# Gate logits of a mixture-of-experts stage taken in strips, one semaphore for each shared weight, and the last sums in another order

**Profile.** How to read it: one execution, slowest core, us unless ns; L and a number is a source line. 1 busy time by engine, 2 the same in 40 slices (tenths; PEclk the granted TensorE clock), 3 DMA queues, 4 the chain that set the end, 5 groups by cost and what they waited for, 6 DMA issues and landing times. The chain is left out here.

```text
span 1037.4 us, 23434 instructions
## 1 busy us (share of the span) xinstructions
PE 978.7 (94%) x9050; PEld 812.7 (78%) x9050; DVE 763.7 (74%) x1946; ACT 567.0 (55%) x1454; POOL 240.2 (23%) x214
## 2 busy tenths in 40 slices
PE   5988999999999999999999777899999999999996
PEld 4977878887888888788878547878878888888773
DVE  6899999999999999999999963886422222222488
ACT  1698697889779887978897921110002222222000
POOL 2022313212231222222122310476701111111000
PEclk9999999999999999999999988999999999999998
DMA  9752654464565356445634808735269999964686
GB/s 316 284 184 87 235 190 175 173 245 138 179 221 212 139 187 245 160 171 205 232 144 165 265 15 325 271 143 189 67 235 326 365 350 356 359 213 160 228 350 243
DMA packets 91705, 226.86 MB, mean 219 GB/s; under 512 B 12738, under 2 KB 29198, under 8 KB 81098
## 3 DMA queue, kind: packets, MB, share of 16 engines
q1 hardware_dynamic: 83056, 211.66, 56.6%
q0 software_dynamic: 7680, 13.31, 3.4%
q10 hardware_dynamic: 858, 0.40, 0.1%
HBM read 174.81 MB, written 62.65 MB: 229 GB/s over the span
## 5 line engine op out<-in xcount | busy, mean ns | idle before, releaser
L599 ACT ACTIVATE L<-L,cum_s 128x128 f32<-128x128 f32 x1024 | 310.6, 392 | 9.6 <-DMA L<-cum_rows 9.4
L1105 PE MATMUL bank<-xnT,win 128*128 128x131 f32 (+1 forms) x2304 | 274.6, 278 | 1.1 <-DVE cvx L765 1.1
L1105 PEld LDWEIGHTS bank<-xnT,win 128*128 128x128 f32 x2304 | 267.3, 193 | 6.3 <-issue 6.3
L609 ACT ACTIVATE L<-L 128x2048 f32<-128x2048 f32 x64 | 121.8, 1903 | 0.1
L1245 PE MATMUL bank<-wout,y 128*128 128x512 f32 x256 | 117.2, 601 | 1.9 <-DVE y L911 1.9
L759 DVE SCALAR_TENSOR_TENSOR cvx<-bank,hw,cvx 128x128 f32<-128x128 f32 x384 | 112.6, 345 | 5.1
L1918 DVE SCALAR_TENSOR_TENSOR tg<-tg,bank 128x256 f32<-128x256 f32 x32 | 13.5, 421 | 136.5 <-ACT tg L1693 136.5
L793 DVE TENSOR_TENSOR L<-L,cbm 128x2048 f32<-128x2048 f32 x48 | 110.2, 2297 | 2.8 <-ACT L L609 2.8
L515 POOL TENSOR_TENSOR L<-L,cbm 128x2048 f32<-128x2048 f32 x16 | 74.1, 4632 | 99.2 <-ACT L L609 99.2
L1245 PEld LDWEIGHTS bank<-wout,y 128*128 128x128 f32 x256 | 47.7, 192 | 54.8 <-issue 52.5
L1201 PE MATMUL bank<-L,xd 128*32 128x128 f32 x2048 | 81.2, 277 | 0.0
(11 more groups left out here) (251 smaller groups left out, 1564.9 us busy)
## 6 DMA issues: line engine op xcount, KB each, us to landing
L<-cum_rows SPq DMA_DIRECT2D x64, 1024.0 KB, 6.5
made_rows<-zeros SPq DMA_DIRECT2D x16, 1024.0 KB, 6.4
w1s<-in_L_ffn_w SPq DMA_DIRECT2D x32, 512.0 KB, 4.7
w3s<-in_L_ffn_w SPq DMA_DIRECT2D x32, 512.0 KB, 6.7
w2s<-in_L_ffn_w SPq DMA_DIRECT2D x32, 512.0 KB, 7.4
w1s<-made_rows SPq DMA_DIRECT2D x16, 1024.0 KB, 7.1
slot_rows<-zeros SPq DMA_DIRECT2D x16, 520.0 KB, 3.9
win<-slot_rows SPq DMA_DIRECT2D x32, 260.0 KB, 5.6
```

Source lines behind the costliest of these rows:

```text
L599: ins = nc.scalar.activation(row, row, ACT.Relu, scale=-1.0, bias=cum_s[:, n % 2, q * PH + h:q * PH + h + 1])
L609: nc.scalar.activation(L[:, q, :, :], L[:, q, :, :], ACT.Exp, scale=-1.0).then_inc(l_rd[q], 1)
L1105: ins = nc.tensor.matmul(into[:, t * wide:(t + 1) * wide], win[:, k, c0 + t * P:c0 + (t + 1) * P], xnT[:, n % 2, k, HALO - halo:HALO + P], ...
```

**Starting point.**

| what | before |
|---|---|
| median of 3 runs (lowest to highest) | 1038.92 us (1038.02 to 1042.76) |
| the profiled execution: its time, its span | 1039.78 us, 1037.4 us |
| PE, busy | 978.7 us (94%) |
| DVE, busy | 763.7 us (74%) |
| ACT, busy | 567.0 us (55%) |
| POOL, busy | 240.2 us (23%) |
| mean granted clock of TensorE | 0.978 |
| PE busy, PEclk, DMA share from 626 to 640 us | 9.21 of 14 us, 0.75, 0.98 |
| PE busy, PEclk, DMA share from 1020 to 1030 us | 5.20 of 10 us, 0.78, 0.87 |

**Task.**

```python
scores = sigmoid(x @ gate_w.T)                 # x: layernormed, 2048 x 512, 32 experts
sc = scores + gate_bias
# the best 2 of 4 groups of experts, then the best 4 experts of these
topk_w = scores[topk_idx] / sum * 2.0
# each expert takes at most 128 tokens, in order; the rest of its tokens are dropped
ob = (silu(buf @ w1) * (buf @ w3)) @ w2        # per expert, 128 x 512
routed = sum_k topk_w[k] * ob[expert_k, slot_k]
shared = (silu(x @ shared_gate) * (x @ shared_up)) @ shared_down
out = x2 + routed + shared                     # x2: the state-space block's output
```

**Change tried.** The logits of a chunk were four accumulated products with the chunk's activations as the stationary operand. Now the four parts k are separate products with the 32 gate columns as the stationary operand, each to its own strip of 32 partitions of the bank; ScalarE copies the bank of a batch, and four further products with a 128x32 stack of identities (`stack`) add the strips and turn them back. `sh_ld` becomes `su_ld` and `sd_ld`, and `sd` is loaded one batch of rows later. On TensorE the logits and sums of the first batch, and `gate(1)`, stand ahead of `up(0)`; `down_expert(31)` stands ahead of `up(10)`. At the end a late chunk's down product is added to its row by itself (`add_late`) before the four weighted rows, and chunks are combined singly or in pairs in another order.

```diff
-ORDER = [0, 1, 2, 3, 10, 4, 5, 11, 6, 7, 12, 8, 13, 9, 14, 15]
+ORDER = [0, 1, 2, 3, 10, 4, 5, 11, 6, 7, 12, 8, 9, 13, 14, 15]
...
             load_batch(1)
-            sp.dma_start(su[:, :, :], shared_up.rearrange("(p k) f -> p k f", k=KH)).then_inc(sh_ld, 16)
-            sp.dma_start(sd[:, :, :], shared_down.rearrange("(k p) f -> p k f", p=P)).then_inc(sh_ld, 16)
+            sp.dma_start(su[:, :, :], shared_up.rearrange("(p k) f -> p k f", k=KH)).then_inc(su_ld, 16)
             load_batch(2)
+            sp.dma_start(sd[:, :, :], shared_down.rearrange("(k p) f -> p k f", p=P)).then_inc(sd_ld, 16)
...
+            def take_parts(b):
+                on.wait_ge(part_ps, b + 1)
+                on.wait_ge(lg_ps, b)
+                nc.scalar.activation(parts[:, :], bank[6][:, :], ACT.Copy).then_inc(part_rd, 1)
...
             take_xnT(3)
+            take_parts(0)
+            take_xnT(4)
             tanh_logits(0)
-            take_xnT(4)
...
+            def add_late(c):
+
+                i = ORDER.index(c)
+                on.wait_ge(base_ld[i // 4], 16 * 4)
+                on.wait_ge(dn_ps, c + 1)
+                nc.vector.tensor_tensor(base_row(i), bank[down_bank(c)][:, :], base_row(i), ALU.add).then_inc(late_rd, 1)
...
             gated(10)
-            combine(0, 1)
+            combine(0)
+            combine(1)
             gated(11)
+            add_late(10)
             combine(2, 3)
+            combine(4)
             gated(12)
-            combine(4, 5)
+            add_late(11)
+            combine(5, 6)
+            combine(7)
             gated(13)
-            combine(6, 7)
+            add_late(12)
+            combine(8, 9)
+            combine(10)
             gated(14)
-            combine(8, 9)
-            combine(10, 11)
+            add_late(13)
+            combine(11, 12)
             gated(15)
-            combine(12, 13)
+            add_late(14)
+            combine(13)
+            add_late(15)
             combine(14, 15)
...
             def logits(c):
...
                 for k in range(KH):
-                    ins = nc.tensor.matmul(bank[6][:, j * EXPERTS:(j + 1) * EXPERTS], xnT(c)[:, k, :], gwT[:, k, :],
-                                           start=(k == 0), stop=(k == KH - 1))
+                    ins = nc.tensor.matmul(bank[6][k * EXPERTS:(k + 1) * EXPERTS, j * P:(j + 1) * P], gwT[:, k, :],
+                                           xnT(c)[:, k, :], start=True, stop=True)
                 if j == BATCH - 1:
-                    ins.then_inc(lg_ps, 1)
+                    ins.then_inc(part_ps, 1)
+
+            def add_parts(b):
+
+                on.wait_ge(part_rd, b + 1)
+                wait_set()
+                for j in range(BATCH):
+                    ins = nc.tensor.matmul(bank[6][:, j * EXPERTS:(j + 1) * EXPERTS], parts[:, j * P:(j + 1) * P],
+                                           stack[:, :], start=True, stop=True)
+                ins.then_inc(lg_ps, 1)
...
             def up(c):
-                on.wait_ge(sh_ld, 32)
+                on.wait_ge(su_ld, 16)
...
             def down(c):
+                on.wait_ge(sd_ld, 16)
...
                 else:
-                    on.wait_ge(comb_rd, ORDER.index(c - 2) + 1)
+                    on.wait_ge(late_rd, c - 1 - EARLY)
...
             gate(0)
+            turn_xn(3)
             logits(2)
-            turn_xn(3)
-            up(0)
+            gate(1)
             logits(3)
             turn_xn(4)
-            gate(1)
+            add_parts(0)
+            up(0)
             logits(4)
...
             turn_xn(8)
+            add_parts(1)
             up(2)
...
             logits(15)
+            down(4)
+            add_parts(3)
             up(5)
-            down(4)
...
             gate(EARLY)
+            down_expert(EXPERTS - 1)
             up(EARLY)
-            down_expert(EXPERTS - 1)
```

More of the change, by code:

```diff
@@ L1311, in early_turns @@
                     for k in range(KH):
-                        nc.tensor.matmul(bank[6][:, c * EXPERTS:(c + 1) * EXPERTS], early.xnT[:, c, k, :],
-                                         early.gwT()[:, k, :], start=(k == 0), stop=(k == KH - 1))
+                        nc.tensor.matmul(bank[6][k * EXPERTS:(k + 1) * EXPERTS, c * P:(c + 1) * P],
+                                         early.gwT()[:, k, :], early.xnT[:, c, k, :], start=True, stop=True)
             def early_gate():
@@ L1350, in moe_stage @@
         low = sb("low", [P, GROUPS, GROUPS])
+        stack = sb("stack", [P, EXPERTS])
         spare_i = sb("spare_i", [P, 1], I32)
@@ L1402, in moe_stage @@
         ae = tg[:, 1, F:2 * F]
+        parts = w2s[:, NBUF // 2].rearrange("p a f -> p (a f)")[:, 0:BATCH * P]
         def hTe(e):
@@ L1440, in got @@
             return w1s[:, 2 * (i % 4):2 * (i % 4) + 2].rearrange("p a k f -> p (a k f)")
-        sh_ld = sem("sh_ld"); dest_rd = sem("dest_rd")
+        su_ld = sem("su_ld"); sd_ld = sem("sd_ld"); dest_rd = sem("dest_rd")
         x_ld = sems("mx_ld", BATCHES); bx_ld = sems("bx_ld", 4); bx_st = sems("bx_st", 4)
@@ L1448, in moe_stage @@
         v_set = sem("v_set"); v_own = sem("mv_own"); g_own = sem("mg_own")
-        xnT_ps = sem("m_xnT_ps"); lg_ps = sem("lg_ps"); cnt_ps = sem("cnt_ps"); g_ps = sem("g_ps"); gu_ps = sem("gu_ps")
+        xnT_ps = sem("m_xnT_ps"); part_ps = sem("part_ps"); part_rd = sem("part_rd"); late_rd = sem("late_rd"); lg_ps = sem("lg_ps"); cnt_ps = sem("cnt_ps"); g_ps = sem("g_ps"); gu_ps = sem("gu_ps")
         dn_ps = sem("dn_ps"); xeT_ps = sem("xeT_ps"); gue_ps = sem("gue_ps"); dne_ps = sem("dne_ps")
@@ L1660, in _ @@
             tanh_gate(2)
+            take_parts(1)
+            take_xnT(8)
             tanh_logits(1)
-            take_xnT(8)
             take_xnT(9)
@@ L1666, in _ @@
             take_xnT(11)
+            take_parts(2)
             tanh_logits(2)
@@ L1672, in _ @@
             take_xnT(15)
+            take_parts(3)
             tanh_logits(3)
@@ L1727, in normed @@
                 on.wait_ge(rstd_rd, b)
-                on.wait_ge(v_set, 12)
+                on.wait_ge(v_set, 13)
                 for c in range(BATCH * b, BATCH * b + BATCH):
@@ L1844, in add_down @@
                     .then_inc(pre_rd, 1)
+            nc.vector.tensor_reduce(stack[:, :], ident[:, :].rearrange("p (k e) -> p e k", e=EXPERTS), AX.X, ALU.add)\
+                .then_inc(v_set, 1)
             nc.vector.tensor_copy(tri[:, :], tri_f[:, :]).then_inc(v_set, 1)
@@ L1858, in _ @@
             nc.vector.tensor_copy(rowno[:, :], rowno_i[:, :]).then_inc(v_set, 1)
-            dve.wait_ge(v_set, 17)
+            dve.wait_ge(v_set, 18)
             nc.vector.memset(goes_on[:, :, 0:1], 0.0).then_inc(v_set, 1)
-            dve.wait_ge(v_set, 18)
+            dve.wait_ge(v_set, 19)
             spread_of(1)
@@ L1931, in combine @@
                     on.wait_ge(got_ld[i % 4], 16 * (i // 4 + 1))
+                    if ORDER[i] >= EARLY:
+                        on.wait_ge(late_rd, ORDER[i] - EARLY + 1)
                 for k in range(TOPK):
                     for i in rows:
-                        c, mine = ORDER[i], base_row(i)
                         if k > 0:
                             own.until(at[i])
-                        ins = nc.vector.scalar_tensor_tensor(out=mine, in0=got(i)[:, k * HID:(k + 1) * HID],
-                                                             scalar=wk[:, c, k:k + 1], in1=mine, op0=ALU.mult, op1=ALU.add)
+                        ins = nc.vector.scalar_tensor_tensor(out=base_row(i), in0=got(i)[:, k * HID:(k + 1) * HID],
+                                                             scalar=wk[:, ORDER[i], k:k + 1], in1=base_row(i),
+                                                             op0=ALU.mult, op1=ALU.add)
                         if k < TOPK - 1:
                             at[i] = own.mark(ins)
-                        elif c < EARLY:
+                        else:
                             ins.then_inc(comb_rd, 1)
[L1943 to L1946, removed]
             gated(10)
-            combine(0, 1)
+            combine(0)
+            combine(1)
             gated(11)
+            add_late(10)
             combine(2, 3)
+            combine(4)
             gated(12)
-            combine(4, 5)
+            add_late(11)
+            combine(5, 6)
+            combine(7)
             gated(13)
-            combine(6, 7)
+            add_late(12)
+            combine(8, 9)
+            combine(10)
             gated(14)
-            combine(8, 9)
-            combine(10, 11)
+            add_late(13)
+            combine(11, 12)
             gated(15)
-            combine(12, 13)
+            add_late(14)
+            combine(13)
+            add_late(15)
             combine(14, 15)
@@ L2005, in wait_set @@
             def wait_set():
-                on.wait_ge(v_set, 18)
+                on.wait_ge(v_set, 19)
             def half(bank_no, w, c):
@@ L2075, in _ @@
             down(2)
```

(1 more changed line is left out.)

**Effect.** Change in run time: -1.1%.

The change makes the kernel faster, by 7.6 to 11 us of 1039. The first comparison gave 1030.67 us (median of 5 runs) against 1041.39 us for the kernel before, a ratio of 0.9892 (95% interval 0.9843 to 0.9941), 11 us. Timed again beside the experiments, the same kernel gave 1032.33 us and 0.9927 (0.9899 to 0.9955), 7.6 us.

A forecast was written before the change was run, and what follows sets the result against it. The prediction took TensorE to be busy throughout between the mixture stage's two ends and its queue to set the end. Front and end gave 1038.9 - 7 - 7 = 1025 us, 1019 to 1031 in 8 of 10 cases.

The forecast's parts named there:

- the end: From `down_expert(31)` to the last store: earlier read-back, earlier sums and a shorter wait of the last `down`, 7 us less.
- the front: Start of the mixture stage: `gate(1)` fills the gap, logits no longer stand behind `up(0)`; 7 to 8 us less.
- That part of the forecast: At the kernel's end, `down_expert(31)` without `up(10)` ahead of it starts 3.6 us earlier; the read-back waits for its store.
- one read-back would start the sums: At the kernel's end, VectorE begins its sums after one read-back instead of two, perhaps 6 us earlier.
- the last `down` would lose its wait of 4.80 us: At the kernel's end, the last `down`, waiting only for the single add, would follow its predecessor; before, it ran 6.14 us.
- TensorE's queue would set it: At the kernel's end, TensorE's queue sets the finish: last `down` about 1021 less the front's gain, then add, sums (5.4), store.
- the strips, counted as a gain of 1 us: Routing logits: about 0.7 us less per chunk, less about 1 us a batch for sums; counted 1 us from about 701.
- Its first step: Mixture stage's start: TensorE some 7 us earlier after `gate(1)` and `up(0)` are both done, routing 6 us earlier.
- its way to be slower: Copy and sums lengthen each batch's routing, last scatters hold the first expert, read-backs leave the end: about 1045 us; slower 0.03.
- the experts pass a lead on: Between the mixture stage's two ends TensorE is busy without waits, so the front's gain should pass on to the end.

**Why the prediction was right, and where it was not.**

The forecast was 1025 us, 14 us less, half of it from the start of the mixture stage and half from the kernel's end. The first comparison gave 1030.67 us, 11 us less; the second 1032.33 us, 7.6 less. The direction held. The first figure lies at the edge of the stated 1019 to 1031 us and the second just outside, so that the range held is in part luck: the size was too large.

**The main cause is the end.** The last expert's down product now runs ahead of `up(10)`, so the rows that the last sums read back are stored and loaded 3.6 us earlier. With the front as changed and the old sums, this one swap made the difference between 2.0 and 5.9 us of gain, and between 83.1 and 79.5 us from `gate(10)` to the end; with the new sums, between 3.9 and 7.6 us of gain. The gains may hold part of a difference of 2.8 us that the traces show in the front, ahead of the swap; the 3.6 us from `gate(10)` on do not. That part of the forecast, 3.6 us earlier, was right to a tenth.

**The new order of the sums may add to it; that is not shown.** The forecast was that one read-back would start the sums, some 6 us earlier in all, and that the last `down` would lose its wait of 4.80 us and take less than 6.14. The changed kernel's first sum started 6.0 us earlier, counted from `gate(10)`, and its last `down` waited 0.80 us and took 3.70. The whole end came out at 75.9 us in one profile and 77.2 in another, against 83.0: 7.1 and 5.9 us, with 7 forecast. Put back alone, the old sums took 1.7 us of the gain (5.9 instead of 7.6); with `up(10)` first, old and new sums gave 2.0 and 3.9 us. Both point one way, but the intervals overlap, and in the traces of the second pair the end is longer with the new sums (84.4 against 83.1 us).

**The step that failed on the end: that TensorE's queue would set it.** In the changed kernel it failed by little: the last `down` was added 0.9 us before the read-back that the last sums needed, in the second profile 2.3 us. The chain that ended last is read-back, sums, read-back, sums; 46% of its last 77 us is waiting for loads. Four buffers, freed by sums, leave each load of 1 MB only as much time as the next sums take, and the loads in the chains of all these kernels, after the first four, took 5.3 to 9.3 us. The gain went with them: where the end's part ran alone, one load took 8.88 us, the last `down` again stood 4.37 us idle and took 6.41, and the gain was 3.1 us; with every tile 128 bytes further on the load took 5.35 us and the gain was 5.8.

**The term that was mis-sized: the front, 7 to 8 us forecast, and in it the strips, counted as a gain of 1 us.** With the front alone changed the kernel took 2.0 us less; in the traces with this front its stretch, from the stage's first turn to the first expert's products, is 2.2 to 5.1 us shorter. Its first step came as forecast: `up(0)` no longer waits 4.79 us, TensorE is 7.2 us earlier after `gate(1)` and `up(0)`, the first choice of experts 6.7 us earlier. With the old logits the 7 us were kept: added to the end's part alone, the front's other edits made this stretch 6.9 us shorter (138.56 against 145.41) and the kernel 9.1 us faster (1028.68 against 1037.73 us). With the strips 2.0 to 4.9 us of it is given back, in two places.

First, the logits. They were counted as 0.7 us cheaper for each chunk, less 1 us a batch. From start to next start a chunk's logits went from 0.81 to 0.36 us, but the steps beside them take longer: a product, the logits and the turn behind it went from 4.99 to 4.67 us with `gate(3)` and from 4.79 to 4.47 with `down(1)`, 0.32 less. The sums cost 0.81 us a batch: of the 1.8 us a batch counted, about 0.5 remains. The page "TensorEngine Tiling (Array Packing)" of the Trainium skill says under "Key Properties" that a change of the tiling mode drains the engine; the 0.13 us lost beside each strip would fit that, but no run here shows the cause. And the sums stand in TensorE's queue behind the turn of chunk 8 and behind `down(4)`, so the choice of the last batch waits 8.09 us for them instead of 4.76, and `count(3)`, the products that count these choices, loses 1.08 us. With the old logits, and `up(5)` ahead of `down(4)` as before, the stretch took 138.56 us, 2 us less than in any trace with strips. The forecast named this lengthening of the routing only as its way to be slower, and gave it no price in the sum.

Second, the clock. `down(0)` now waits 1.8 us for VectorE. In the changed kernel it then ran below the full clock and `up(2)` later at the full one; with the front alone changed it was the other way round. The views of the two kernels by stretch (PE, PEld, DVE, ACT and POOL busy, granted clock, DMA share, GB/s), the changed kernel first:

```profile
651.10:656.40 5.30, 5.28 (x8) 2.02 (x8) 5.06 (x15) 0.00 (x0) 0.70 (x1) 0.68 1.03 398
664.20:667.90 3.70, 3.70 (x35) 3.58 (x34) 3.01 (x24) 0.28 (x1) 2.79 (x4) 1.00 0.76 266
```

```profile
649.60:653.20 3.60, 3.60 (x9) 1.41 (x9) 3.42 (x13) 0.00 (x0) 0.00 (x0) 1.00 1.04 399
663.70:669.40 5.70, 5.70 (x37) 5.58 (x37) 4.11 (x27) 0.28 (x1) 4.41 (x5) 0.65 0.71 265
```

The first row of each is `down(0)`, the second `up(2)`; 0.68 and 0.65 are means over a stretch that ran partly at 1.2 and partly at 2.4 GHz. A wait for VectorE stands ahead of both stretches at the lower clock. What the lower clock costs depends on what follows, as the timelines show from the turn of chunk 8 on, the changed kernel first:

```profile
662.75 0.74 PE L2001 MATMUL bank<-ident,win 128*128 128x128 f32 x4 [1.29 <-DVE win L1742]
663.33 0.98 PE L2021 MATMUL bank<-stack,w2s 128*128 128x32 f32 x8
664.14 3.82 PE L2048 MATMUL bank<-m_xnT,su 128*128 128x128 f32 x32
```

```profile
661.22 1.13 PE L1987 MATMUL bank<-ident,win 128*128 128x128 f32 x4 [2.99 <-DVE win L1742]
662.14 1.76 PE L2007 MATMUL bank<-stack,w2s 128*128 128x32 f32 x8
663.71 5.74 PE L2034 MATMUL bank<-m_xnT,su 128*128 128x128 f32 x32
```

This turn waits for VectorE in both kernels and starts 35.7 and 35.8 us after the stage's first turn: the slow `down(0)` cost nothing by then. The turn, the sums and `up(2)`, the same instructions with no wait between them, then take 5.1 us in the first kernel and 8.2 in the second. That is 3.1 us, and the whole stretch differs by 2.7 (140.7 and 143.4). Why the clock fell at `down(0)` in four profiles (stretches of 140.6 to 141.8 us) and from the turn of chunk 8 on in two (143.40 and 143.45 us), with the same instructions there, stays open.

**What was right as forecast.** `gate(1)` fills the gap ahead of `up(0)`. The separate semaphores for the two shared weights, to which the forecast gave no share, did nothing that can be measured: with one semaphore and the old order of loads, `up(0)` waited no more and the kernel still took 10.5 us less than before (6.5 to 14.3), because `gate(1)` stands in the gap. That the experts pass a lead on, as the forecast said, was right: they took 183.4 us in every trace.

**What stays open** is whether the tiles' place makes the read-backs land earlier, where the clock falls, and, in the times, the price of the strips and the worth of the new sums.

**What to carry to other kernels.**

Where the last stage reads back what earlier engines stored, look for the instruction that ends the store: one product moved ahead of another that nothing was waiting for gave about half of what this change brought. A gap before a load can be closed by putting independent work into it; splitting the semaphore added nothing then. A cheaper form of a product is worth what its results gain in time of arrival: copies and sums that it brings have to be placed, and here they went into the queue behind a product of 3.5 us.

**What the runs showed of the hardware.**

A read-back of 1 MB by the sync engine's queue, with others and stores under way, took 5.3 to 9.3 us in the chains that ended last, after the first four. At one place in the same order of work it took 5.35 to 5.47 us in four profiles, and 7.94 and 8.88 in the two of kernels whose tiles lie 128 bytes lower. As an estimate, the fit on the Trainium skill's page "DMA: Bandwidth & Descriptors" ("Anatomy of one DMA — SWDGE (gpsimd) path"), made for GpSimd's DMAs, gives 4.4 us for 1 MB; every load in the chains here took longer.

The state-space stage, which no kernel changed up to its last products, ended anywhere from 625.05 to 627.32 us, and the kernel before ran between 1034.95 and 1049.91 us in all its timed runs. Parts worth 2 to 4 us are therefore better priced by stretches counted from a common start, and even there the granted clock moved the front by nearly 3 us between kernels with the same front (140.6 and 143.4 us).
